# Value and output weights of a windowed attention multiplied head by head ahead of six layers, with all weights split once and kept in DRAM

### What is the reference?

```python
x = x + attn(layernorm(x), w_attn, b_attn, w_proj, b_proj)   # 8 x 256 x 128, causal, 16 heads of 8
x = x + stack(layernorm(x), ...)

# stack: DIM 128, DEPTH 6, HEADS 16, DIM_HEAD 64, WINDOW 32, INNER 1024
for i in range(6):
    qkv = shift_tokens(x) @ Wqkv[i]                # 128 -> 3 * 1024
    q, k, v = heads of qkv
    q, k = rotary(l2norm(q) * qs), rotary(l2norm(k) * ks)
    p = softmax(mask(8 * q k^T over this window of 32 and the one before))
    out = (p @ v).transpose(0, 2, 1, 3).reshape(b, n, 1024)
    x = out @ Wo[i] + x                            # 1024 -> 128
    x = gated_feed_forward(shift_tokens(x)) + x
```

### Which lines change?

For each layer and head the weights of values and output are multiplied ahead (`fold`): the product U of a head is 128 x 128, so that the attention's probabilities times x U give the head's part of the output in full width. This is done in the first attention, two folds for each of its batch rows 1 to 6, in the banks of the scores. ScalarE and VectorE split the products, GpSimd splits the weights of q and k, and all are stored in DRAM. In the layers, a tile has eight projections (four for q and k, four for x U) through the same two banks; `vk` is filled without zeros; the values of all pairs accumulate in one 128 x 128 tile, and `feed_wo` and sixteen transposes become two transposes. The exponentials go to PSUM, and the division by the sums comes ahead of the transposes of the probabilities. The buffer of the projected values is twice as wide. Weights of the next layer are loaded already split, each block of 512 columns after its last use (`renew`). All engines have new orders, and the loop runs over pairs of units; only TensorE's order is shown here.

```diff
 
-        vk = sb("vk", [P, NW, PAIRS, 2, D])
+        vk = sb("vk", [P, NW, PAIRS, C])
...
+        def load_weights(sp, at, j):
+            src = weights[bass.ds(at, 1), :, :].rearrange("o p n -> p (o n)")
+            sp.dma_start(w_t[:, j, :, :].rearrange("p k n -> p (k n)").bitcast(F32), src).then_inc(w_in[j].sem, 16)
...
+            FOLD_SLOTS = (2, 6)
+            turns = []
+            for b in range(B):
+                for i in range(PAIR_HEADS):
+                    turns.append((b, i, None))
+                    if i in FOLD_SLOTS and 1 <= b <= L:
+                        turns.append((b, i, FOLD_SLOTS.index(i)))
...
+                    def store_qk(item):
+                        layer, j = divmod(item, QK_BANKS)
+                        sp.wait_ge(qk_lo_g.sem, item + 1)
+                        sp.dma_start(weights[layer * BANKS + j, :, :],
+                                     qk_split[:, item % 2, :, :].rearrange("p k n -> p (k n)").bitcast(F32)).then_inc(qk_stored[item % 2].sem, 16)
+
+                    def load_fold(layer, half):
+                        if layer > 0:
+                            sp.wait_ge(fold_p.sem, fold_p.at(layer - 1, half))
+                        rows = slice(64 * half, 64 * half + 64)
+                        for dst, src in ((wvt_s, wvt), (wo_s, wo)):
+                            sp.dma_start(dst[rows, :, :], src[layer, rows, :, :]).then_inc(fold_in[half].sem, 16)
+
+                    def store_u(layer, half):
+                        sp.wait_ge(u_lo_d.sem, u_lo_d.at(layer, half))
+                        at = layer * BANKS + QK_BANKS + 2 * half
+                        sp.dma_start(weights[at:at + 2, :, :].rearrange("j p n -> p j n"),
+                                     u_split[:, :, :, :].rearrange("p j k n -> p j (k n)").bitcast(F32)).then_inc(u_stored.sem, 16)
...
+                                store_qk(item)
+                                if item + 2 < L * QK_BANKS:
+                                    load_raw(item + 2)
+                        if b <= L:
+                            if b < L:
+                                load_fold(b, 0)
+                            store_u(b - 1, 0)
+                        spill(b - 1)
+                        if b <= L:
+                            if b < L:
+                                load_fold(b, 1)
+                            store_u(b - 1, 1)
+                        if b == 2:
+                            for i in range(2):
+                                sp.wait_ge(qk_stored[i].sem, 16 * QK_BANKS // 2)
+                            sp.wait_ge(u_stored.sem, u_stored.at(0, 31))
+                            for j in range(BANKS):
+                                load_weights(sp, j, j)
...
+                    def split_qk(item):
+                        pool.wait_ge(raw_in[item % 2].sem, raw_in[item % 2].at(item // 2, 15))
+                        if item >= 2:
+                            pool.wait_ge(qk_stored[item % 2].sem, qk_stored[item % 2].at(item // 2 - 1, 15))
+                        G.tensor_copy(qk_split[:, item % 2, 0, :], raw[:, item % 2, :]).then_inc(qk_hi_g.sem, 1)
+                        pool.wait_ge(qk_hi_g.sem, item + 1)
+                        G.tensor_tensor(qk_split[:, item % 2, 1, :], raw[:, item % 2, :], qk_split[:, item % 2, 0, :],
+                                        ALU.subtract).then_inc(qk_lo_g.sem, 1)
...
+                        dve.wait_ge(u_hi_a.sem, u_hi_a.at(layer, half))
+                        at = score_banks(layer + 1, FOLD_SLOTS[half], half)
+                        V.tensor_tensor(u_split[:, :, 1, :], ps[:, at:at + 2, :], u_split[:, :, 0, :], ALU.subtract).then_inc(u_lo_d.sem, 1)
...
+                        act.wait_ge(fold_p.sem, fold_p.at(layer, half))
+                        if (layer, half) != (0, 0):
+                            act.wait_ge(u_stored.sem, 16 * (2 * layer + half))
+                        at = score_banks(layer + 1, FOLD_SLOTS[half], half)
+                        S.activation(u_split[:, :, 0, :], ps[:, at:at + 2, :], ACT.Copy).then_inc(u_hi_a.sem, 1)
...
+                    def fold(layer, half):
+
+                        b, i = layer + 1, FOLD_SLOTS[half]
+                        pe.wait_ge(fold_in[half].sem, fold_in[half].at(layer, 31))
+                        wait_scores_read(pe, b, i, half)
+                        rows = slice(64 * half, 64 * half + 64)
+                        for a in range(PAIRS):
+                            out_u = ps[:, score_banks(b, i, half) + a // 4, (a % 4) * C:(a % 4 + 1) * C]
+                            last = M.matmul(out_u, wvt_s[rows, a, :], wo_s[rows, a, :], start=True, stop=True)
+                        last.then_inc(fold_p.sem, 1)
 
...
-        PJ_BANK = ((0, 0, 1, 0, 1, 0), (1, 0, 0, 1, 1, 1))
-        PJ_BEFORE = {(0, 0): (1, 1, 2), (1, 5): (0, 1, 3), (0, 1): (0, 0, 0), (0, 2): (1, 1, 5), (0, 3): (0, 0, 1), (1, 0): (0, 0, 2), (1, 1): (0, 0, 3), (1, 4): (0, 1, 0), (0, 5): (0, 1, 1), (0, 4): (0, 1, 4), (1, 2): (0, 0, 5), (1, 3): (0, 0, 4)}
-        V_TURN = ((1, 0), (0, 1))
+        PJ_BANK = ((0, 1, 0, 1, 0, 0, 1, 1), (0, 1, 0, 1, 1, 1, 0, 0))
+        PJ_BEFORE = {(0, 1): (0, 1, 4), (0, 2): (0, 0, 0), (0, 3): (0, 0, 1), (0, 4): (0, 0, 2), (1, 5): (0, 0, 3), (0, 5): (0, 0, 4), (0, 6): (0, 1, 5), (1, 0): (0, 0, 5), (1, 1): (0, 0, 6), (1, 2): (0, 1, 0), (1, 3): (0, 1, 1), (1, 6): (0, 1, 2), (0, 7): (0, 1, 3), (1, 7): (0, 1, 6), (1, 4): (1, 0, 7), (0, 0): (1, 1, 7)}
+        PJ_FIRST = (0, 0, 0, 0, 1, 1, 0, 0)
+        PJ_ENTRY = (1, 4)
...
-                for s in range(LOOP_FROM, B):
-                    step(layer * (B // 2), s, layer + 1 if s == B - 1 else None)
-                with eng.Fori(0, LOOP_FROM // 2) as i:
-                    for s in range(B, B + 2):
-                        step(layer * (B // 2) + i, s)
-            for s in range(UNITS - LOOP_FROM, STEP_LAST + 1):
+            with eng.Fori(0, (LOOP_END - LOOP_FROM) // 2) as i:
+                for s in range(LOOP_FROM, LOOP_FROM + 2):
+                    step(i, s)
+            for s in range(LOOP_END, STEP_LAST + 1):
                 step(0, s)
 
...
-                                sp.dma_start(vk[lo:lo + 32, w, :, hp, :], src[:, :, hp, :]).then_inc(vk_in[t].sem, 16)
-
-                def load_qkv(layer, kind):
-                    split = in_register(sp, w_split_g[kind].at(layer - 1))
+                                src = un[32 * k:32 * k + 32, bass.ds((n % 2) * TT + tile, 1), hp, :]
+                                sp.dma_start(vk[lo:lo + 32, w, :, :].rearrange("p a c -> p (a c)"),
+                                             src.rearrange("p o n -> p (o n)")).then_inc(vk_in[t].sem, 16)
+
+                def renew(layer, j):
+                    qk = j < QK_BANKS
+                    at = in_register(sp, layer * BANKS + j)
+                    read = in_register(sp, qk_p.at(layer * B - 1, QK_BANKS + j) if qk else u_p[0].at(layer * B - 1, j - QK_BANKS))
                     sp.wait_ge(setup_done.sem, 1)
-                    sp.wait_ge(w_split_g[kind].sem, split)
...
+                        sp.wait_ge(used.sem, read)
+                    load_weights(sp, at, j)
 
...
                         for t in range(TT):
                             copy_v(layer * B + i, t)
-                    copy_v(layer * B + (B + 1), 0)
-                    load_wo(layer + 1)
-                    copy_v(layer * B + (B + 1), 1)
+                    renew(layer + 1, 4)
+                    renew(layer + 1, 2)
+                    renew(layer + 1, 6)
+                    renew(layer + 1, 3)
+                    renew(layer + 1, 0)
+                    renew(layer + 1, 1)
+                    renew(layer + 1, 5)
+                    copy_v(layer * B + 7, 0)
+                    renew(layer + 1, 7)
+                    copy_v(layer * B + 7, 1)
+                    copy_v(layer * B + 8, 0)
+                    copy_v(layer * B + 8, 1)
+                    copy_v(layer * B + 9, 0)
                     load_w1(layer + 1)
+                    copy_v(layer * B + 9, 1)
...
+                def soft_scale(u, t):
                     if not live(u):
                         return
                     n = index(u)
                     dve.wait_ge(li_d.sem, li_d.at(n, t))
-                    dve.wait_ge(av_p.sem, av_p.at(n, t))
-                    if t > 0 or not (isinstance(n, int) and n < 1):
-                        dve.wait_ge(otp.sem, otp.before(n, t))
-                    V.tensor_tensor(on[:, :].rearrange("p (h e) -> p h e", h=H), tile_scores(t),
-                                    linv[:, t, :, None].broadcast_to([P, H, D]), ALU.mult).then_inc(on_d.sem, 1)
+                    V.tensor_tensor(prob[:, t, :].rearrange("p (h k) -> p h k", h=H), tile_scores(t),
+                                    linv[:, t, :, None].broadcast_to([P, H, 2 * WIN]), ALU.mult).then_inc(pn_d.sem, 1)
 
...
+                def copy_u(u, t, j):
```

(191 more changed lines are left out.)

285 lines of the change are left out of this document (129 added, 156 removed).

### Where does the old version spend its time?

How to read it: one execution, slowest core, us unless ns; L and a number is a source line. 1 busy time by engine, 2 the same in 40 slices (tenths; PEclk the granted TensorE clock), 3 DMA queues, 4 the chain that set the end, 5 groups by cost and what they waited for, 6 DMA issues and landing times.

```text
span 1896.4 us, 58188 instructions
## 1 busy us (share of the span) xinstructions
PE 1821.8 (96%) x21088; PEld 1461.0 (77%) x21088; DVE 1569.4 (83%) x2302; ACT 1324.4 (70%) x2500; POOL 1313.3 (69%) x1979
## 2 busy tenths in 40 slices
PE   7999579999999999999999999999999999999996
PEld 5666367888788788887887887887887887888884
DVE  5777468888888888888889888888888989889873
ACT  6777457767777677776677766777676776777773
POOL 7431367777877677777778777778776778777760
PEclk9999789999999999999999999999999999999997
DMA  3000023222233222232222242221332222322221
GB/s 119 7 7 8 7 56 102 55 67 53 63 88 91 59 56 63 65 110 67 52 63 66 53 120 55 61 67 50 78 100 62 64 53 63 81 62 66 56 68 49
DMA packets 406829, 120.01 MB, mean 63 GB/s; under 512 B 393632, under 2 KB 401824, under 8 KB 406560
## 3 DMA queue, kind: packets, MB, share of 16 engines
q1 hardware_dynamic: 406560, 116.42, 23.3%
HBM read 19.86 MB, written 2.10 MB: 12 GB/s over the span
## 4 chain that ended last, share of the span: by engine, by line
PE 77%; issue 4%; ACT 3%; DVE 3%; POOL 1%; ACTq 0%; DVEq 0%; POOLq 0%
PE ps L1447 9%; PE ps L1405 9%; PE ps L1426 9%; PE ps L1387 8%; PE ps L1370 8%; PE ps L1486 7%; PE ps L1372 6%; PE ps L1371 6%; PE ps L1416 4%; PE ps L1436 4%; PE ps L1497 3%; PE ps L1400 1%; PE ps L1463 1%; DVE rot L1043 1%; PE ps L1455 1%
## 5 line engine op out<-in xcount | busy, mean ns | idle before, releaser
L1043 DVE TENSOR_TENSOR rot<-ps,rope_l 128x1024 f32<-128x1024 f32 x384 | 468.3, 1220 | 108.0 <-ACT sq L1195 52.9
L934 POOL TENSOR_TENSOR rot<-rot 128x512 f32<-128x512 f32 x384 | 489.6, 1297 | 80.2 <-DVE rot L1043 76.1
L975 POOL TENSOR_TENSOR rot<-rot,rnorm 128x1024 f32<-128x1024 f32 x192 | 365.9, 1905 | 16.1
L1195 ACT ACTIVATE sq<-ps 128x512 f32<-128x512 f32 x384 | 223.0, 595 | 115.8 <-PE ps L1372 114.1
L1370 PE MATMUL ps<-wqkv_hi,xs_hi 128*128 128x512 f32 x576 | 283.2, 492 | 16.0 <-DVE rot L1043 12.3
L1019 DVE TENSOR_REDUCE ssum<-sq 128x16 f32<-128x1024 f32 x192 | 229.5, 1215 | 62.1 <-ACT sq L1195 60.7
L1387 PE MATMUL ps<-ident_s,rot 128*128 128x128 f32 x1536 | 235.6, 276 | 11.5 <-POOL rot L975 7.4
L1387 PEld LDWEIGHTS ps<-ident_s,rot 128*128 128x128 f32 x1536 | 186.2, 141 | 70.2 <-POOL rot L975 19.0
L1222 ACT ACTIVATE kT<-ps 64x512 f32<-64x512 f32 x384 | 226.8, 591 | 18.4 <-PE ps L1387 15.0
L1372 PE MATMUL ps<-wqkv_hi,xs_lo 128*128 128x512 f32 x576 | 230.0, 399 | 0.0
L1371 PE MATMUL ps<-wqkv_lo,xs_hi 128*128 128x512 f32 x576 | 229.1, 398 | 0.0
(11 more groups left out here) (120 smaller groups left out, 3545.3 us busy)
## 6 DMA issues: line engine op xcount, KB each, us to landing
vk<-vn SPq DMA_DIRECT2D x1440, 64.0 KB, 2.1
wqkv_s<-wqkv_dram SPq DMA_DIRECT2D x18, 512.0 KB, 5.5
wo_s<-wo_dram SPq DMA_DIRECT2D x6, 512.0 KB, 3.5
w_s<-w_dram SPq DMA_DIRECT2D x6, 341.0 KB, 3.7
w_s<-w_dram SPq DMA_DIRECT2D x6, 192.0 KB, 3.4
out_dram<-x SPq DMA_DIRECT2D x8, 128.0 KB, 1.8
out_dram<-rot SPq DMA_DIRECT2D x8, 128.0 KB, 1.8
x<-x_dram SPq DMA_DIRECT2D x1, 896.0 KB, 5.0
```

Source lines behind the costliest of these rows:

```text
L934: last = G.tensor_tensor(cos[:, :, s, :], cos[:, :, s, :], sin[:, :, 1 - s, :], ALU.add)
L975: G.tensor_tensor(v, v, rnorm[:, t, kind * H:(kind + 1) * H, None].broadcast_to([P, H, D]), ALU.mult).then_inc(nrm_g.sem, 1)
L1043: V.tensor_tensor(dst, src[:, None, :, :].broadcast_to([P, 2, H // 2, D]), tab[:, :, None, :].broadcast_to([P, 2, H // 2, D]), ALU.mult).t ...
```

### How fast was the old version?

| what | before |
|---|---|
| time, median of 3 runs (lowest to highest) | 1899.96 us (1897.31 to 1900.51) |
| profiled execution, its own time | 1898.15 us |
| its span | 1896.4 us |
| TensorE busy | 1821.8 us, 96% |
| VectorE busy | 1569.4 us, 83% |
| ScalarE busy | 1324.4 us, 70% |
| GpSimd busy | 1313.3 us, 69% |
| share of TensorE in the chain that ended last | 77% |
| DMA packets, data | 406829, 120.01 MB |

### What happened to the run time?

The edit saved 3.5% of the run time.

The change made the kernel faster: 1832.57 us (median of 4 runs, 1830.43 to 1836.63) against 1899.74 us before, a ratio of 0.9651 with a 95% interval of 0.9634 to 0.9669.

What follows compares the result with a forecast made beforehand. The prediction took TensorE's stream to bound the layers. From 1900 us it took 105 for the shorter stream and added 30 for the fold, 20 for reloads and 24 for VectorE waits: about 1869 us, range 1820 to 1918.

Steps and rivals of the forecast that it cites:

- 2.2 us less stream per unit: Layers: Wo product and transposes removed, four projections and two transposes added; net 105 us less over 48 units.
- the layer changes: Five layer changes: split weights, held in one buffer, are reloaded and arrive late; 4 us each, 20 us added.
- short and were mostly hidden: Layers: the old kernel's weight splits were called short and mostly hidden, so their removal got no term.
- VectorE's waits: Layers: VectorE keeps 30.16 us of work while sixteen results pass two projection banks; 0.5 us per unit, 24 us added.
- The fold: First attention, TensorE already full: twelve times sixteen small instructions, 21 us, with score-bank waits about 30 us added.
- The way to the other side: Layers: VectorE's chain cannot run closer than about 33.5 us per unit; about 1935 us; slower by over 0.2%: 0.22.
- the first step: Six layers: TensorE sets the time, busy 33.99 us of a unit's 34, VectorE 30.16, ScalarE 24.05.

### Why the prediction missed

The prediction was faster, 1869 us with a range of 1820 to 1918 us, 31 us under the old time; 1832.57 us was measured, 67 us under. The direction was right and the time lay in the range, but the gain was more than twice the forecast.

- **The main cause: a shorter unit in the layers.** The change takes the Wo product and sixteen transposes out of each unit and puts in four projections and two transposes, in new orders. An ordinary unit took 33.23 us before and takes 31.33 us after, about 90 us over the layers; the layers with start and end are 103.5 us shorter. TensorE's stream sets most of the new pace: with 1.85 us more matmuls per unit, 89 us, the new kernel took 57 us more. The prediction forecast 2.2 us less stream per unit, 105 us, and gave 0.5 us back for waits, net 1.7 us or 81 us, so the net was nearly right. That 105 and 103.5 are so close is luck: the 103.5 us hold about 16 us from the layer changes and the loop.
- **The step that failed: the layer changes.** The prediction added 20 us for weights that arrive late at five layer changes, and put the old kernel's own loss there at nothing ("short and were mostly hidden"). In the trace before, thirteen units were longer than the ordinary one, 24.6 us in all; after, five are, 8.8 us. So this came out 16 us cheaper and not 20 us dearer, 36 us in all, as much as the whole error. Of the 24.6 us, 9.7 lie in the five units with the splits; the old kernel without these and their loads took 1891.48 us, 8 us less. The other 14.9 lie in eight units where, by their place, the old loop over the layers turned: VectorE and ScalarE stood still there for 8.8 and 9.4 us in all, for nothing that the profile shows, and the new loop has no such place. The reloads themselves made TensorE wait 7.5 us in six waits.
- **VectorE's waits.** "I give 0.5 us per unit, 24 us, to new waits", because VectorE keeps its 30.16 us of work while the unit shrinks. No such loss is seen: the exchanged pieces took 1.74 us less and the unit 1.90 us. The 2.2 us had been too much, since a projection was counted as 0.69 us where one directly follows another, and the four more cost 0.83 us each; the two errors nearly cancel. Short waits do lie in the new unit, for of 1.85 us of matmuls added to each only 1.29 us came out as time; how many of them the old unit had is not known. With 1.21 us more VectorE work per unit, 58 us, the new kernel took only 1838.82 us, 6 us more, so a busy share of 92.6% did not mean that VectorE set the pace.
- **The fold.** 30 us were given; the layers start 41.8 us later, and with the fold left out the kernel took 1793.60 us, 39 us less. TensorE's own part was 23.8 us (21 forecast); the score banks, which hold a folded product until VectorE has read it, cost 13.0 us of waiting, 7.0 us of it behind one late store, and some of the rest is the low clock after that wait.
- **The way to the other side.** A VectorE chain that cannot follow, 33.5 us per unit, was named as the risk. In the new order it did not come. In the old order it was there already, at 33.23 us: the projection behind the Wo product started 0.05 us after VectorE's rope (its rotation of queries and keys), which frees the bank. With five of the eight pairs of the Wo product left out, 2.3 us of stream per unit, and all else as it was, the old kernel took 1933.19 us, 33 us more. TensorE then waited 64.3 us in 1400 us for ropes, and ran at a low clock after some of these waits. So the first step, "TensorE sets the time", held of the old kernel only together with this chain, and the shorter stream paid only with orders that put other work there: in the new one, `values`, `feed_w2` and transposes stand between the last q or k projection of the first tile and the next projection. What the new orders would give without the shorter stream no run shows.

The sum, worked out again: 1896.4 - 103.5 + 41.8 = 1834.7 us, the span of the profiled execution after. The forecast was 36 us too high. The layer changes make 36 us of this, the unit's pace 9 us (81 forecast, about 90 measured) and the medians 5.5 us, as they lie further apart than the two profiled spans; the fold takes 12 us off, and the start and end of the pipeline, which gained less than full units, 2 us.

The busy share of TensorE, 96% before and after, says nothing of this. The Trainium skill ("Perfetto Trace Analysis", section "Identifying the Most-Contended Engine") warns that matmul busy time is not a good measure of how close a kernel is to roofline, because pipelined matmuls look smaller in the trace. This case agrees that the share is no measure of headroom: in a stretch that reads 99.5% busy, 89 us of added matmuls cost 57 us. Here short waits lay hidden under matmuls that counted as running.

### What carries over to other kernels?

Count the stream of the pacing engine by the spacing of starts, and price the change by it; but look up what each removed piece covers: a long instruction group between a projection and the next use of its bank can be hiding another engine's chain, and without it the time may rise. A view of waits does not rule this out; compare the start of the next piece with the end of what releases it. Price the units at layer changes and loop turns apart from the ordinary ones, before as well as after. A second engine at 90% is no limit by itself: ask which of its results is awaited, and when. Work moved into an earlier stage whose engine is full costs its whole length there, and the turn of the buffers that it borrows on top.

### What did the runs show of the hardware?

Short waits can cost TensorE more than their length. In the old kernel with the shortened Wo product, a wait of 1.47 us, close behind one of 0.43 us, was followed by 4 us at a granted clock of 0.59, so mostly at 1.2 instead of 2.4 GHz, and 512-column matmuls came 0.43 us apart instead of 0.23. Another pair of waits of the same lengths in that run was followed by 4 us at 1.00, so the length of the wait alone does not decide. The Trainium skill ("TensorE: Matmul & The Clock Gate", section "HAM oscillation — how this bites in real kernels") describes waits between blocks of matmuls, 3 to 5 us long in its example, that send the array back to half rate each time. The trace agrees that waits do so again and again, with 0.95 to 0.98 as the mean clock over each 100 us of that run's layers, where the kernel before had 1.00; but here waits of 1.5 us were enough, and not each time.

Twice the data cost the copies into `vk` almost no time: each now moves 128 KB instead of 64 KB, in far fewer packets (99750 in the whole kernel instead of 406829), and its median from issue to landing went from 2.1 to 2.3 us.
